# First adjacency loop: one absolute block in five added to its neighbour on VectorE, eight TensorE groups per chunk for ten

**Trace summary.** One profiled execution on the slowest core, in us unless ns is written; L12 is line 12 of the kernel. 1 busy time (PEld: TensorE's weight loads), 2 busy tenths in 40 slices (PEclk: granted clock), 3 DMA queues, 4 the chain that ended last, 5 costly groups with the idle time before them and its releaser, 6 DMA issues.

```text
span 1541.6 us, 21779 instructions
## 1 busy us (share of the span) xinstructions
PE 1350.4 (88%) x6590; PEld 844.3 (55%) x6590; DVE 948.1 (61%) x2669; ACT 649.5 (42%) x1098; POOL 544.3 (35%) x490
## 2 busy tenths in 40 slices
PE   4998999999999999997699995999999999557880
PEld 2443444444444445455588884466666666446770
DVE  6775868677777677674223233777777777534333
ACT  3454443444444444442244442655555555223330
POOL 2102020211202020223155554335546555647772
PEclk9999999999999999997799998999999999869895
DMA  9689899797979797874455552888989888146655
GB/s 317 260 330 339 301 341 351 255 338 260 335 270 338 257 352 250 306 247 166 143 199 178 198 184 96 297 295 308 301 300 305 300 296 269 46 145 183 180 155 204
DMA packets 116593, 392.92 MB, mean 255 GB/s; under 512 B 19732, under 2 KB 45363, under 8 KB 87056
## 3 DMA queue, kind: packets, MB, share of 16 engines
q1 hardware_dynamic: 73408, 330.86, 62.5%
q10 hardware_dynamic: 30256, 37.08, 7.1%
q0 software_dynamic: 12832, 23.81, 4.3%
HBM read 337.38 MB, written 59.51 MB: 257 GB/s over the span
## 4 chain that ended last, share of the span: by engine, by line
PE 49%; issue 11%; POOL 9%; DVE 9%; DMA 5%; ACT 2%; SPq 0%; DVEq 0%; POOLq 0%; ACTq 0%
PE agg L663 14%; PE d L754 6%; PE s L647 5%; POOL rows_scratch L1552 5%; POOL y_scratch L1561 4%; PE d L707 4%; PE agg L790 3%; DMA rows_scratch<-xrow,idx 2%; PE d L602 2%; PE d L717 2%; DVE adj_over_wb L363 2%; PE u L739 2%; PE u L741 1%; PE u L740 1%; ACT h L985 1%
## 5 line engine op out<-in xcount | busy, mean ns | idle before, releaser
L663 PE MATMUL agg<-m,xn 128*128 128x512 f32 (+1 forms) x800 | 398.6, 584 | 0.0
L1336 DVE TENSOR_TENSOR m<-s,ring 128x512 f32<-128x512 f32 (+1 forms) x400 | 268.8, 677 | 165.0 <-PE s L647 118.7
L957 ACT ACTIVATE mabs<-m 128x512 f32<-128x512 f32 (+1 forms) x400 | 242.8, 618 | 297.1 <-DVE m L1336 286.6
L647 PE MATMUL s<-ymov,ysta 128*128 128x512 f32 (+1 forms) x400 | 250.5, 630 | 31.5 <-DVE m L1336 17.9
L1561 POOL DMA_INDIRECT y_scratch<-yo,ids x216 | 215.0, 996 | 165.5 <-DVE yo L1240 94.0
L1552 POOL DMA_INDIRECT rows_scratch<-xrow,idx x160 | 188.9, 1180 | 177.2 <-DVE idx L1171 92.2
L663 PEld LDWEIGHTS agg<-m,xn 128*128 128x128 f32 x800 | 151.8, 190 | 67.6 <-issue 45.9
L985 ACT ACTIVATE h<-u,wb 128x512 f32<-128x512 f32 x162 | 111.4, 688 | 172.2 <-PE u L741 171.6
L647 PEld LDWEIGHTS s<-ymov,ysta 128*128 128x128 f32 x400 | 75.4, 190 | 174.3 <-issue 91.2
L1538 POOL TENSOR_TENSOR rstd<-vareps,mhalf 128x4 f32<-128x4 f32 x30 | 38.6, 1288 | 368.5 <-DVE vareps L1065 368.5
L754 PE MATMUL d<-wb,h 128*128 128x128 f32 x1296 | 167.6, 281 | 0.2 <-ACT h L985 0.2
(11 more groups left out here) (194 smaller groups left out, 1808.1 us busy)
## 6 DMA issues: line engine op xcount, KB each, us to landing
ring<-in_adj_in SPq DMA_DIRECT2D x180, 1024.0 KB, 6.0
ring<-in_adj_out SPq DMA_DIRECT2D x30, 1024.0 KB, 8.7
wb<-blob_scratch SPq DMA_DIRECT2D x27, 834.0 KB, 4.5
rows_scratch<-yo ACTq DMA_DIRECT2D x81, 260.0 KB, 4.8
stage<-in_adj_out SPq DMA_DIRECT2D x19, 1024.0 KB, 8.5
ring<-in_adj_in SPq DMA_DIRECT2D x20, 784.0 KB, 5.2
xt<-rows_scratch SPq DMA_DIRECT2D x54, 260.0 KB, 3.9
wb<-blob_scratch SPq DMA_DIRECT2D x27, 449.0 KB, 4.5
```

The source lines that it names most:

```text
L647: pe.matmul(sbank[s % 2][:, 0:n], ysta[:, s * P:(s + 1) * P], ymov[:, k % 2, 0:n], start=True, stop=True).then_inc(s_made, 1)
L663: pe.matmul(abank[:, 0:n], xn[:, b, :], m[:, b % M_BUFS, 0:n], start=b == 0, stop=b == NB - 1).then_inc(S["agg_blocks"], 1)
L957: act.activation(mabs[:, b % ABS_BUFS, 0:width(k)], m[:, b % M_BUFS, 0:width(k)], ACT.Abs).then_inc(abs_made, 1)
L1336: dve.tensor_tensor(m[:, s % M_BUFS, 0:width(k)], sbank[s % 2][:, 0:width(k)], slot_part(LOAD_AT[k, l, False][0], s % LB, width(k)), ALU.m ...
```

**Timings so far.**

| | us |
|---|---|
| median of 3 runs | 1542.15 (1541.89 to 1548.74) |
| the profiled execution: its time | 1543.55 |
| the profiled execution: its span | 1541.6 |
| PE busy in the span | 1350.4 (88%) |
| VectorE busy in the span | 948.1 (61%) |
| ScalarE busy in the span | 649.5 (42%) |

**Reference program.**

```python
def _L0_gnn_ref(input, A, h0, y):          # input = layernorm(x), N = 5000, F = 128
    adj = A * (y @ y.T)
    row_l1 = jnp.maximum(jnp.sum(jnp.abs(adj), axis=1, keepdims=True), EPS)
    adj = adj / row_l1
    support = adj @ input
    return (1.0 - AL) * support + AL * h0

x = x + _L0_gnn_ref(_layernorm(x), adj, h0, y)
x = x + _L0_ffn_ref(_layernorm(x), ...)    # shared FFN and top-2 of 8 experts
x = x + _L1_gnn_ref(_layernorm(x), adj, adj, weight, bias)   # adj @ nodes, and sum_j adj[i,j]*adj[j,i]
x = x + _L1_ffn_ref(_layernorm(x), ...)    # top-2 of 8 experts
```

**Change tried.** In each chunk the 40 blocks of |m| are taken in eight sets of five. VectorE adds the fifth block of a set to the fourth in place (`fold_abs`, right behind its product of step 5g+6), and PE then runs its four row-sum matmuls on the first four blocks of the set at step 5g+7. The waits on `abs_added` and the reuse of the 8 buffers follow the sets of five. The sums of the transposed products stay at their steps. The diff in full:

```diff
--- before.py
+++ after.py
@@ -34,6 +34,8 @@
 H_BUFS = 3
 ABS_BUFS = 8
 GROUPS = P // 32
+FOLD = GROUPS + 1
+FOLDS = NB // FOLD
 
 HID = (4, 2)
 TILE = CW
@@ -293,7 +295,7 @@
     ring_landed = [sem(f"ring_landed{i}") for i in range(7)]
     edges_read, redge_chain = sem("edges_read"), sem("redge_chain")
     cols_added, cols_made, groups_made = sem("cols_added"), sem("cols_made"), sem("groups_made")
-    abs_copied = sem("abs_copied")
+    abs_copied, abs_folded = sem("abs_copied"), sem("abs_folded")
     graph_weights_landed, h0_landed = sem("graph_weights_landed"), sem("h0_landed")
     s_made, m_made, abs_made, abs_added = sem("s_made"), sem("m_made"), sem("abs_made"), sem("abs_added")
     rowsum_made, rl_chain = sem("rowsum_made"), sem("rl_chain")
@@ -536,6 +538,7 @@
             sp.dma_start(ring[:, l, :], adj_in[0, :, l * LB * CW:(l + 1) * LB * CW]).then_inc(ring_landed[l], 16)
         sp.wait_ge(SA["agg_blocks"], CH * NB)
         sp.wait_ge(abs_made, CH * NB)
+        sp.wait_ge(abs_folded, CH * FOLDS)
         sp.dma_start(wgs, wg[0:2 * D, :].rearrange("(g d) o -> d g o", g=2)).then_inc(graph_weights_landed, 16)
         sp.dma_start(wedge, wg[2 * D:2 * D + 1, :].to_broadcast([P, D])).then_inc(graph_weights_landed, 16)
         sp.dma_start(wbias, wg_bias.to_broadcast([P, D])).then_inc(graph_weights_landed, 16)
@@ -666,14 +669,13 @@
                     shared_down(k - 2, A_AT["down"].index(s))
                 if isinstance(k, int) and k == 1 and s == 0:
                     turn_b2()
-                if agg and s >= 6 and s % GROUPS == 2:
-                    l = s // GROUPS - 1
-                    if l < LOADS - 1:
-                        add_abs(k, l)
-                    if l in PAIRS[k] and l != k:
+                if agg and s % FOLD == 2 and 7 <= s < STEPS - 1:
+                    add_abs(k, s // FOLD - 1)
+                for l in PAIRS[k] if agg else ():
+                    if l != k and s == max(8, LB * l + 6):
                         add_cols(k, l)
-                    if l == LOADS - 1:
-                        add_abs(k, l)
+                if agg and s == STEPS - 1:
+                    add_abs(k, FOLDS - 1)
                 if mid and s == 3:
                     j = k - 1
                     wait(pe, abs_copied, k)
@@ -699,14 +701,15 @@
 
         def add_abs(k, g):
 
-            wait(pe, abs_made, k * NB + (g + 1) * GROUPS)
+            wait(pe, abs_made, k * NB + (g + 1) * FOLD)
+            wait(pe, abs_folded, k * FOLDS + g + 1)
             if g == 0:
                 wait(pe, abs_copied, k)
                 pe.wait_ge(consts_set, 1)
             for i in range(GROUPS):
                 last = pe.matmul(dbank[1][32 * i:32 * i + 32, 0:width(k)], pick[0],
-                                 mabs[:, (g * GROUPS + i) % ABS_BUFS, 0:width(k)],
-                                 start=g == 0, stop=g == NB // GROUPS - 1)
+                                 mabs[:, (g * FOLD + i) % ABS_BUFS, 0:width(k)],
+                                 start=g == 0, stop=g == FOLDS - 1)
             last.then_inc(abs_added, 1)
 
         def add_cols(k, l):
@@ -939,7 +942,7 @@
                     wait(act, SA["agg_turned"], j)
                     act.copy(aggf[:], abank[:]).then_inc(SA["aggf_made"], 1)
                 if mid and s == 1:
-                    act.wait_ge(abs_added, k * (NB // GROUPS))
+                    act.wait_ge(abs_added, k * FOLDS)
                     wait(act, cols_added, cols_done(j, CH))
                     wait(act, rowsum_made, j)
                     act.copy(absum[:], dbank[1][:]).then_inc(abs_copied, 1)
@@ -952,8 +955,8 @@
                 if agg and 1 <= s <= NB:
                     b = s - 1
                     wait(act, m_made, k * NB + b + 1)
-                    if b % GROUPS == 0:
-                        wait(act, abs_added, k * (NB // GROUPS) + b // GROUPS + 1 - ABS_BUFS // GROUPS)
+                    if b % FOLD == ABS_BUFS % FOLD or b % GROUPS == 0:
+                        wait(act, abs_added, k * FOLDS + (b - ABS_BUFS) // FOLD + 1)
                     act.activation(mabs[:, b % ABS_BUFS, 0:width(k)], m[:, b % M_BUFS, 0:width(k)], ACT.Abs
                                    ).then_inc(abs_made, 1)
                 if mid and s == A_AT["copy"]:
@@ -1335,6 +1338,8 @@
                     wait(dve, abs_made, k * NB + s + 1 - M_BUFS)
                     dve.tensor_tensor(m[:, s % M_BUFS, 0:width(k)], sbank[s % 2][:, 0:width(k)],
                                       slot_part(LOAD_AT[k, l, False][0], s % LB, width(k)), ALU.mult).then_inc(m_made, 1)
+                if agg and s % FOLD == 1 and s > FOLD:
+                    fold_abs(k, s // FOLD - 1)
                 b = s - 1 if k else s - 8
                 if agg and 0 <= b < NB and b // LB in PAIRS[k]:
 
@@ -1398,6 +1403,13 @@
                     wait(dve, xnf_high, j + 1)
                     split_low(dve, xnfl[:], xnf[:], xnfh[:]).then_inc(xnf_split, 1)
 
+        def fold_abs(k, g):
+
+            b = g * FOLD + GROUPS
+            into, fifth = mabs[:, (b - 1) % ABS_BUFS, 0:width(k)], mabs[:, b % ABS_BUFS, 0:width(k)]
+            dve.wait_ge(abs_made, k * NB + b + 1)
+            dve.tensor_tensor(into, into, fifth, ALU.add).then_inc(abs_folded, 1)
+
         a_pipeline(dve, a_iteration)
         make_table(0)
         run_tiles(0, TILES)
```

**Predicted.** PE was taken to bound the first loop. From 1542 us, 19 were subtracted for the removed row-sum groups and 8 added for additions landing on the path, giving 1531 us, with a range from 1521 to 1543.

**Effect.** Run time went up by 0.63%.

| | before | as changed |
|---|---|---|
| median, us | 1545.44 (16 runs) | 1555.81 (16 runs) |
| ratio to before | | 1.0063, 95% interval 1.005 to 1.0077 |
| the profiled execution: its time | 1543.55 | 1559.57 |
| the profiled execution: its span | 1541.6 | 1557.8 |

The change made the kernel slower by 0.63%, about 9.7 us. Its profiled execution is 4 us above its own median, so its span is not compared with that of before as a whole, but by stages.

A forecast was written before the change was run, and what follows sets the result against it.

The forecast's parts named there:

- PE sets the pace in the loop: First loop, 320 to 390 us: PE busy for 69.3 of 70 us at full granted clock, VectorE for 52.2.
- Twenty groups at 1.0 us are 20 us, and 19 are left: First loop: 20 of 100 row-sum groups removed, all on PE's chain; 1 us taken off for the first chunk.
- The first chunk returns little: First chunk: DMA at 0.97 and PE busy for only 20.7 of 40 us, so 1 us was taken off.
- not for loads: First loop, before the products: VectorE waits mostly for PE, 94.8 of 129.6 us, rather than for loads.
- One addition in six lands on the path, 8 us: First loop, VectorE: of 80 added additions one in six delays PE by 0.61 us, so 8 us come back.
- the two terms of the sum: First loop: 19 us saved by removed PE groups, and 8 us given back by VectorE's additions.
- Slower if VectorE is already the limit where transposed products are made: At 55 of 100 loads: 44 additions cost 30 us against 20 saved, 1552 us; chance 0.13 for slower by over 0.5%.

**Why the prediction was wrong.**

The main cause: the 20 us that PE was relieved of came to about 1 us of time, and the 80 additions on VectorE cost about 10.8 us. The changed kernel without its additions, which leaves every fifth block out of the row sums, took 0.9993 of the time before, and with them 1.0063. The saving went in two places. The new schedule parted groups that had stood side by side, which cost 6.6 us in the five chunks from the fifth to the ninth. And in the second to fourth chunk PE ran into waits for ScalarE and for DMA: without the additions these chunks took 220.6 us for 214.7, parted groups having a share in that too.

- "PE sets the pace in the loop": right for the kernel before. With two groups per chunk less, no additions, the groups side by side and two DMAs of the second chunk issued later, the fifth to ninth chunk fell from 351.5 to 340.5 us, 1.1 us for each of ten removed groups, and the whole kernel became 12.8 us faster. It was half right for the changed kernel: with the same PE work and the additions the five chunks took 349.9 us, PE was busy for 338.1 of them, and it idled 7.9 us before 12 of its row-sum groups, waiting for their blocks.
- "Twenty groups at 1.0 us are 20 us, and 19 are left": this step failed; about 1 us came. It took the price of a group from one place and applied it wherever a group stands. A group alone lengthens a step by 1.19 us, a second one right beside it by 0.86. Before, each of the 45 groups on transposed products stood beside a group on absolute blocks; the new spacing of five against four parted 38 of them, which by these intervals takes back 38 x 0.33 = 12.5 us of PE's time. In the kernel before, parting 18 in the fifth to ninth chunk cost 5.4 us. Putting the groups together again in the kernel without additions gave 6.6 us in the same chunks. The Trainium skill says on the page "TensorEngine Tiling (Array Packing)", under Tiling Modes, that changing the tiling mode drains TensorE. The traces agree in that a group of 32-column matmuls entered from 128-column ones costs 0.3 us more than one entered from another such group; they do not show a drain as such, and no run separates it from other costs of the entry.
- The same step overlooked the new phase against ScalarE. In the second chunk ScalarE stood for 6.8 us at the issue of a DMA behind two large stores, and the sixth group of five needed just the next absolute block. PE idled for 6.1 us and then ran at the granted clock of 0.50. The chunk took 70.7 us for 61.6, and 68.4 without the additions. With two of the small DMAs that clear scratch issued later in that chunk, behind other work, it took 61.5, but the third chunk took 88.1 us for 81.7, as ScalarE and VectorE then waited at the next stores. What this phase costs in all is not settled: 5.9 us by the second to fourth chunk of the profiled executions, 1.9 by the ratios, with an uncertainty of some 5 us.
- "The first chunk returns little": it cannot be told apart from noise. The first chunk ended at 76.8 us before and at 75.0 to 78.2 in the six kernels with eight groups, and two kernels that are alike up to there differ by 2.6 us. But the forecast stopped too early. The second and third chunk returned nothing either: together they took 143.9 us before, and no less in any kernel with eight groups. In all six of those VectorE waited 6.0 to 8.8 us in the third chunk for loads of transposed partners, nearly all of it for one load, against 2.1 to 3.9 with ten groups, so "not for loads" holds in the later chunks and not here.
- "One addition in six lands on the path, 8 us": the term was close, 10.8 us measured, and this is partly luck. An addition cost 0.08 us in the fifth to ninth chunk where PE had its parted groups to do, and 0.24 us where it had not, and over the whole kernel with the groups side by side the same additions cost 20.7 us. So the two terms of the sum were not independent. The length of one, 0.69 us in the forecast, was 0.67 on average. The Trainium skill's page "VectorE: DVE Perf Modes", under the TRN2 errata, gives 691 ns for such an addition of 512 elements; the trace agrees, with a median of 683 ns over both widths.
- "Slower if VectorE is already the limit where transposed products are made": it named 10 us slower (1552 for 1542), and 9.7 came. That is luck, as it counted 30 us of additions against 20 saved, and the runs showed 10.8 us of additions against 1 saved.
- Of the profiled loss 9.1 us lie in the first loop. The rest of that execution lies in stages that the change does not touch; they took 847.8 us for 840.7, and 839.8 to 847.4 in the other kernels, which did not touch them either. The medians differ by 10.4 us and the ratio gives 9.7, so the loop holds nearly all of the loss.

**What to carry to other kernels.**

Price a removed instruction by the intervals from step to step that it stands in, alone and beside its neighbours, and count how many neighbours the new schedule parts; busy time per instruction hides that. Check each stage by itself: a saving of the pacing engine returns nothing in a stage that waits for loads or stores, as in the second and third chunk here. Before moving work to an engine that has spare time on average, look at the steps where the relieved engine will now arrive early: the added work costs more just where the saving would come through (0.24 us an addition for 0.08). A kernel with the saving and without its price is one run, and here it told the sign: level with before, so any price makes the change slower.

**What was not expected of the hardware.**

- Four fp32 matmuls of 32 columns on four parts of the array add 0.86 us to a step when others of their kind precede them and 1.19 us alone, so the entry costs 0.3 us.
- A small DMA (260 KB) that ScalarE issued behind 3 MB of stores held the engine at the issue in the second chunk: for 3.6 us in the kernel before, 6.8 in the changed one, 7.2 without its additions, 1.3 with the additions and groups two steps later. In that last kernel one held it for 12.9 us in the third chunk. The median of these DMAs in the changed kernel was 0.34 us. Why it is 3.6 us in one kernel and 6.8 in the next was not settled.
- The hold falls on whatever ScalarE issues next, and not on this DMA alone: in the kernel before, a store of 64 KB held it for 7.4 us at 142.5 us. In the changed kernel the same store took 0.52 us to issue, and with the two clearing DMAs of the second chunk issued eight steps later it was held again, for 6.6 us.
- Starting an fp32 addition of 512 elements right behind another instruction took VectorE 0.60 us from start to start, where the record of one lasts 0.68.
